# A transformer block on 8 cores: modulation columns in three groups, second x load sooner, later modulation weights loaded from round 1 on

### What does this kernel compute?

```python
ada = silu(c) @ ada_w + ada_b                       # (8, 6*576)
shift_msa, scale_msa, gate_msa, shift_mlp, scale_mlp, gate_mlp = split(ada, 6, axis=1)
h = layernorm(x) * (1 + scale_msa) + shift_msa      # x: (8, 1024, 576)
qkv = h @ qkv_w + qkv_b                             # 576 -> 1728
# reshaped (without a transpose) to n=32 blocks of t=512: "ntkd" einsum,
q, k, v = qkv.reshape(n, t, 3, 16, 36)              # attention is over the 16 heads
attn = softmax(einsum('nthd,ntkd->nthk', q * 36 ** -0.5, k))   # of one token
out = einsum('nthk,ntkd->nthd', attn, v)
x = x + gate_msa * (out @ proj_w + proj_b)
h = layernorm(x) * (1 + scale_mlp) + shift_mlp
x = x + gate_mlp * (gelu(h @ fc1_w + fc1_b) @ fc2_w + fc2_b)   # 576 -> 2304 -> 576
```

### Which lines change?

The 20 columns of the first two modulation vectors are made in three groups of features (0 and 1, 2 and 3, 4), each in a bank of its own, and the last chunk is added in two parts, so that each quarter-0 feature waits for its own group alone. The second x load is issued ahead of the qkv weights' second group, and its statistics and normalisation come two steps sooner. The loads of J0 to J8 are issued in rounds 1 to 5 in place of beside tiles 5 to 15 and rounds 0 to 2; all ten jobs run in rounds 3 to 9; the three gate steps run in rounds 10, 11 and 12 in place of all in round 6. Weight jobs shift with them, and the wait for GpSimd's own jobs goes from round 21 to round 24. VectorE adds chunk 2 before the first normalisation.

```diff
--- before.py
+++ after.py
@@ -47,6 +47,10 @@
 JOBS = W2_FIRST + W2_JOBS
 NT = NQ * TQ
 
+COLUMN_GROUPS = ((0, 2), (2, 4), (4, 5))
+FIRST_COLUMNS = 2 * 128
+
+
 LATE_JOBS = {0: 19, 3: 20, 7: 21, 9: 22, 11: 23, 13: 24, 15: 25}
 LATE_STATISTICS = {1: 1, 10: 2, 17: 3}
 
@@ -61,13 +65,13 @@
 
 TILES_BESIDE = [2, 2, 2, 2, 2, 1, 0, 2, 2, 2, 2, 2, 2, 2, 0, 2, 2, 2, 2, 2, 2, 2, 0, 0, 0, 0, 0, 0, 0, 0, 0, 0]
 HALVES_BESIDE = [0, 0, 0, 0, 0, 0, 0, 0, 0, 0, 0, 0, 0, 0, 0, 0, 0, 0, 0, 0, 0, 0, 1, 1, 1, 1, 1, 1, 1, 1, 0, 1]
-ADA_LOADS = {"U": {5: 0, 7: 5, 9: 1, 11: 6, 13: 2, 15: 7}, "S": {0: 3, 1: 8, 2: 4}}
-ADA_AFTER = {0: "J2", 1: "J7", 2: "W3 J3", 3: "J8", 4: "J4", 5: "J9"}
-GATES_BESIDE = 6
-JOB_AFTER = [7, 8, 9, 14, 16, 18, 20, 29, 30]
+ADA_LOADS = {1: (0, 5), 2: (1, 6), 3: (2, 7), 4: (3, 8), 5: (4,)}
+ADA_AFTER = {1: "W3", 3: "J0", 4: "J5 J1", 5: "J6 J2", 6: "J7", 7: "J3 J8", 8: "J4", 9: "J9"}
+GATES_BESIDE = {10: 0, 11: 1, 12: 2}
+JOB_AFTER = [8, 10, 11, 13, 14, 16, 18, 29, 30]
 NORM_AFTER = 30
 
-BESIDE = ["B2", "", "B3 Y1", "W1", "B4", "L", "B5 L", "L", "B6 L", "L J0", "Y2", "J5", "W2", "J1", "Y3", "J6", ""]
+BESIDE = ["B2", "Y1", "B3 W1", "", "B4", "L", "B5 L", "L", "B6 L", "L", "Y2", "", "W2", "", "Y3", "", ""]
 
 
 TAIL = ("Q32 T31 P0 O30 R0 Q33 P1 O31 F0 Q34 P2 R1 X0 X1 F1 I0 X2 I1 N0 R2 X3 I2 N1 X4 I3 F2 I4 N2 P3 N3 R3 P4 N4 F3 R4 "
@@ -99,7 +103,8 @@
     turned, behind, low = [], [], []
     for i in range(last):
         fills = [("U",) + tiles.pop(0) for _ in range(TILES_BESIDE[i])] + [("P",) + halves.pop(0) for _ in range(HALVES_BESIDE[i])]
-        fills += [("G", n, 0) for n in range(3)] if i == GATES_BESIDE else []
+        if i in GATES_BESIDE:
+            fills.insert(1, ("G", GATES_BESIDE[i], 0))
         copies = [({"U": "H", "P": "R", "G": "D"}[step], a, b) for step, a, b in fills]
         added = [("F", a, b) for step, a, b in behind if step == "R"], [("F", a, b) for step, a, b in copies[:1] if step == "R"]
         chunk = [turned.pop(0)] if turned else []
@@ -343,7 +348,7 @@
             if j < 4:
                 return None, 0
             if j < ADA_JOBS - 1:
-                return None, j - 3
+                return None, j - 3 + (j - 4 == KC - 1)
             if j < W1_FIRST:
                 return {9: 1, 10: 0}.get(j, j - 2), 0
             if j < W2_FIRST:
@@ -373,6 +378,9 @@
         def quarter(c):
             return slice(c * QT, (c + 1) * QT)
 
+        def group_of(k):
+            return next(g for g, (first, end) in enumerate(COLUMN_GROUPS) if first <= k < end)
+
         def features(f):
             return min(P, 3 * D - f * P)
 
@@ -422,6 +430,7 @@
         def fill_bank(*at):
             return fill_banks[at]
 
+        COLUMN_BANKS = (0, 1, BANK_V)
         G_MAIN = 512
         G_COLUMNS = 2 * (D - G_MAIN)
         block = ctx.enter_context(nc.Block())
@@ -513,7 +522,7 @@
 
                         sp.wait_ge(job_done, W2_FIRST - ADA_JOBS)
                         sp.dma_start(tok[:, 0:NT // 2, :], x_rows[:, 0:NT // 2, :]).then_inc(xres_in[0], 16)
-                if step == "S" and a == 2 * GQ + 5:
+                if step == "S" and a == 3 * GQ:
                     sp.wait_ge(own_done, len(own_jobs))
                     for k in range(1, 3):
                         at = slice(2 * k + 2, 2 * k + 4)
@@ -598,17 +607,13 @@
 
                     pool.wait_ge(wq_low, FULL)
                     mask_slot(1)
-                n = a * FT + b if step == "U" else a
-                if n in ADA_LOADS.get(step, ()):
-
-                    if step == "U":
-                        pool.wait_ge(u_low, n)
-                    elif n:
-                        pool.wait_ge(s_mm, n)
-                    pool.wait_ge(ada_acc, KC)
-                    j = ADA_LOADS[step][n]
-                    for rows, src in jobs[j][0]:
-                        pool.dma_start(job_room(j, rows, src), src).then_inc(stage_in[stage_signal(j)], 16)
+                if step == "S" and a in ADA_LOADS:
+
+                    pool.wait_ge(s_mm, a)
+                    pool.wait_ge(ada_acc, KC + 1)
+                    for j in ADA_LOADS[a]:
+                        for rows, src in jobs[j][0]:
+                            pool.dma_start(job_room(j, rows, src), src).then_inc(stage_in[stage_signal(j)], 16)
                 if step == "J" and a < KC and jobs[a][2][1]:
 
                     c = jobs[a][2][1]
@@ -663,10 +668,9 @@
             act.wait_ge(silu_done, 1)
             act.wait_ge(ada_in[0], 16)
             act.activation(ada_sum[:, 0:MSA], ada_stage[:, 0, :], ACT.Copy, scale=silu_c[:, 0:1]).then_inc(ada_acc, 1)
+            act.dma_start(tok[:, TQ:2 * TQ, :], x_blocks[0, TQ:2 * TQ].rearrange("t p d -> p t d")).then_inc(x_in[1], 16)
             for g in range(1, PAIRS):
                 act.dma_start(wq_stage[:, 2 * g:2 * g + 2], qkv_w[:, 2 * g:2 * g + 2]).then_inc(wq_in[g], 16)
-                if g == 2:
-                    act.dma_start(tok[:, TQ:2 * TQ, :], x_blocks[0, TQ:2 * TQ].rearrange("t p d -> p t d")).then_inc(x_in[1], 16)
             act.dma_start(tok[:, 2 * TQ:NT, :], x_blocks[0, 2 * TQ:NT].rearrange("t p d -> p t d")).then_inc(x_in[2], 16)
 
             def high(j, mm, done, bank, c, k, shift, with_bias):
@@ -697,8 +701,8 @@
             high_weights(0)
             for step, a, b in order:
                 if step == "L":
-                    if (a, b) == (0, 0):
-                        act.wait_ge(mods_set, 2)
+                    if a == 0:
+                        act.wait_ge(mods_set, 2 * (group_of(b) + 1))
                     high(a * KC + b, ln1_mm, ln1_high, first_bank(a, b), a, b, SHIFT_MSA, True)
                 if step == "B":
                     high_weights(a)
@@ -753,7 +757,7 @@
                     high(a * KC + b, att_mm, att_high, att_bank(a, b), a, b, None, True)
                 if step == "N":
                     if (a, b) == (0, 0):
-                        act.wait_ge(mods_set, 4)
+                        act.wait_ge(mods_set, 2 * len(COLUMN_GROUPS) + 2)
                     high(a * KC + b, ln2_mm, ln2_high, second_bank(a, b), a, b, SHIFT_MLP, False)
 
             act.wait_ge(f_in, 16)
@@ -830,18 +834,27 @@
                     last = dve.scalar_tensor_tensor(out=wq_l[at], in0=wq_stage[at], scalar=WSCALE, in1=wq_h[at], op0=ALU.mult, op1=ALU.subtract)
                 last.then_inc(wq_low, 1)
 
-            def take_columns(at, src):
-
-                dve.tensor_copy(mods[:, at, :], src[:, 0:KC]).then_inc(mods_set, 1)
-                dve.tensor_scalar(mods[:, at + 1, :], src[:, KC:2 * KC], 1.0, None, ALU.add).then_inc(mods_set, 1)
+            def take_columns(at, src, first=0, end=KC):
+
+                dve.tensor_copy(mods[:, at, first:end], src[:, first:end]).then_inc(mods_set, 1)
+                dve.tensor_scalar(mods[:, at + 1, first:end], src[:, KC + first:KC + end], 1.0, None, ALU.add).then_inc(mods_set, 1)
+
+            def take_group(g):
+
+                dve.wait_ge(mods_mm, g + 1)
+                take_columns(SHIFT_MSA, ps[:, COLUMN_BANKS[g]], *COLUMN_GROUPS[g])
+                dve.wait_ge(mods_set, 2 * (g + 1))
 
             def add_chunk(c):
 
                 r = slice(0, P if c < KF else REM + 1)
                 dve.wait_ge(ada_in[c], 16)
                 dve.wait_ge(ada_acc, c)
-                dve.scalar_tensor_tensor(out=ada_sum[r, 0:MSA], in0=ada_stage[r, c, :], scalar=silu_c[r, c:c + 1], in1=ada_sum[r, 0:MSA],
-                                         op0=ALU.mult, op1=ALU.add).then_inc(ada_acc, 1)
+                total, chunk = (w.rearrange("p (v n) -> p v n", v=2) for w in (ada_sum[r, 0:MSA], ada_stage[r, c, :]))
+                parts = (slice(0, D),) if c < KC - 1 else (slice(0, FIRST_COLUMNS), slice(FIRST_COLUMNS, D))
+                for at in parts:
+                    dve.scalar_tensor_tensor(out=total[:, :, at], in0=chunk[:, :, at], scalar=silu_c[r, c:c + 1], in1=total[:, :, at],
+                                             op0=ALU.mult, op1=ALU.add).then_inc(ada_acc, 1)
 
             dve.wait_ge(x_in[0], 16)
             for t in range(TQ):
@@ -849,17 +862,19 @@
             means(0)
             dve.wait_ge(silu_done, 1)
             add_chunk(1)
+            add_chunk(2)
             normalize(0, tok[:, 0:TQ, :], ln1_norm)
-            for c in range(2, KC):
+            for c in range(3, KC):
                 add_chunk(c)
+            take_group(0)
             low_weights(0)
-            dve.wait_ge(mods_mm, 1)
-            take_columns(SHIFT_MSA, ps[:, BANK_V])
-            dve.wait_ge(mods_set, 2)
+            take_group(1)
 
             for step, a, b in order:
                 if step == "L":
                     j = a * KC + b
+                    if (a, b) == (0, KF - 1):
+                        take_group(2)
                     low_first(j, ln1_high, ln1_part, ln1_low, first_bank(a, b), a, b, SHIFT_MSA)
 
                     if a == 0 and b % 2:
@@ -1025,10 +1040,10 @@
 
         @block.tensor
         def _(pe):
```

(11 more changed lines are left out.)

### What does the profiler show before the change?

How to read it: one execution, slowest core, us unless ns; L and a number is a source line. 1 busy time by engine, 2 the same in 40 slices (tenths; PEclk the granted TensorE clock), 3 DMA queues, 4 the chain that set the end, 5 groups by cost and what they waited for, 6 DMA issues and landing times.

```text
span 489.6 us, 11314 instructions; the slowest of 8 cores (478.6 to 489.6 us)
## 1 busy us (share of the span) xinstructions
PE 421.4 (86%) x3848; PEld 357.2 (73%) x3848; DVE 267.3 (55%) x599; ACT 188.1 (38%) x458; POOL 86.3 (18%) x81
## 2 busy tenths in 40 slices
PE   0477948988997978589789999999999999999995
PEld 0455837866887867467567778888888888888884
DVE  0766854972675676378866655654324442342224
ACT  2143726772776666357733333213111221111110
POOL 4412163221159893000000000000000000000000
PEclk9998987995999899969999999999999999999999
DMA  7995988730299577700300313010000000010001
GB/s 199 319 278 83 214 182 214 144 103 2 66 234 197 142 175 160 220 1 3 97 2 2 98 50 122 1 50 1 2 0 24 27 3 1 1 50 0 2 1 50
DMA packets 32386, 43.10 MB, mean 88 GB/s; under 512 B 3639, under 2 KB 22085, under 8 KB 32202
## 3 DMA queue, kind: packets, MB, share of 16 engines
q1 hardware_dynamic: 26987, 24.53, 20.6%
q0 software_dynamic: 2304, 8.82, 7.2%
q10 hardware_dynamic: 3039, 9.02, 6.3%
HBM read 30.28 MB, written 2.36 MB: 67 GB/s over the span
## 4 chain that ended last, share of the span: by engine, by line
PE 63%; DVE 10%; issue 7%; DMA 7%; ACT 6%; SPq 4%; POOL 1%; DVEq 0%; ACTq 0%; POOLq 0%
PE ps L1231 21%; PE ps L1256 21%; PE ps L1113 9%; PE ps L1201 4%; DMA big<-qkv_out 3%; SPq L471 3%; DMA stage_gates<-biases 2%; DMA tok<-x 2%; PE ps L1048 1%; PE ps L1164 1%; PE ps L1148 1%; PE ps L1035 1%; ACT probs_h L741 1%; DVE w_l L822 1%; DVE qkv_out L875 1%
## 5 line engine op out<-in xcount | busy, mean ns | idle before, releaser
L1256 PE MATMUL ps<-big 128*128 128x288 f16 x864 | 116.3, 286 | 0.0
L1256 PEld LDWEIGHTS ps<-big 128*128 128x128 f16 x864 | 84.4, 98 | 19.6
L766 ACT ACTIVATE big<-ps,f_bias 128x256 f32<-128x256 f32 x72 | 34.0, 474 | 165.4 <-PE ps L1231 162.2
L1113 PE MATMUL ps<-xh,big 128*128 128x256 f16 (+1 forms) x504 | 78.8, 292 | 10.4 <-DVE qkv_out L875 5.2
L984 DVE CAST big<-big 128x256 f16<-128x256 f32 x72 | 21.0, 292 | 102.1 <-ACT big L766 102.1
L1113 PEld LDWEIGHTS ps<-xh,big 128*128 128x128 f16 (+1 forms) x504 | 51.1, 105 | 21.9 <-issue 14.1
L1231 PE MATMUL ps<-xh,w_h 128*128 128x256 f16 x360 | 62.8, 273 | 0.0
L1231 PE MATMUL ps<-xh,w_l 128*128 128x256 f16 x360 | 58.9, 273 | 0.0
L1231 PE MATMUL ps<-xl,w_h 128*128 128x256 f16 x288 | 43.2, 273 | 0.0
L1231 PEld LDWEIGHTS ps<-xh,w_h 128*128 128x128 f16 x360 | 35.2, 98 | 5.8
L1231 PEld LDWEIGHTS ps<-xh,w_l 128*128 128x128 f16 x360 | 35.2, 98 | 4.1
(11 more groups left out here) (135 smaller groups left out, 657.2 us busy)
## 6 DMA issues: line engine op xcount, KB each, us to landing
big<-qkv_out SPq DMA_DIRECT2D x128, 64.0 KB
stage_gates<-L_cond_fc_w SPq DMA_DIRECT2D x9, 576.0 KB, 4.0
big<-L_cond_qkv_w ACTq DMA_DIRECT2D x7, 640.0 KB, 18.8
tok<-L_cond_fc_w POOLq DMA_DIRECT2D x6, 576.0 KB, 6.9
w_l<-L_cond_ada_w ACTq DMA_DIRECT2D x4, 576.0 KB, 11.4
w_l<-L_cond_ada_w POOLq DMA_DIRECT2D x4, 576.0 KB, 7.2
out<-tok SPq DMA_DIRECT2D x3, 576.0 KB, 2.8
tok<-x_blocks ACTq DMA_DIRECT2D x1, 1152.0 KB, 26.2
```

The lines of the kernel that those rows point to most:

```text
L766: act.activation(gelu[:, m % 3, :], ps[:, fc1_bank(m), 0:QT], ACT.Gelu, bias=f_bias[:, m:m + 1], scale=1 / WSCALE).then_inc(gelu_done, 1)
L1113: last = pe.matmul(ps[0:m, bank, 0:QT], wa[:, 0:m], xa[:, quarter(a)], start=(i == 0), stop=(i == PASSES - 1))
L1256: last = pe.matmul(ps[:, 2 * u + k, 0:HALF], ga[:, m % 3, u * P:(u + 1) * P], wa[:, m, k * HALF:(k + 1) * HALF], start=(m == 0 and i == 0) ...
```

### How long did it take before?

| | before |
|---|---|
| median of 3 runs (lowest to highest) | 492.02 us (490.11 to 493.06) |
| the profiled execution | 491.18 us |
| its span, slowest core (all cores) | 489.6 us (478.6 to 489.6) |
| PE busy | 421.4 us, 86% |
| DVE busy | 267.3 us, 55% |
| ACT busy | 188.1 us, 38% |
| POOL busy | 86.3 us, 18% |
| DMA, mean rate | 43.10 MB, 88 GB/s |

### What did the forecast say?

The prediction took the head to be bound by a chain, not by TensorE's rate. Its terms, 3 + 3 + 5 + 1 - 2, took 10 us off, giving 482.5 us, range 477 to 489.

### Faster or slower?

New time over old: 1.008, so slower.

| | before | after |
|---|---|---|
| median (lowest to highest), 9 runs each | 491.14 us (488.65 to 493.52) | 494.58 us (493.57 to 499.2) |
| ratio, 95% interval | | 1.008 (1.0045 to 1.0114) |
| spans of the 8 cores in the profiled execution, mean | 484.2 us | 488.3 us |
| slowest span | 489.6 us | 493.5 us |

The change makes the kernel 0.8% slower, where 482.5 us had been forecast.

A forecast was written before the change was run, and what follows sets the result against it.

The forecast's parts named there:

- The gates, one a round: Score rounds: one gate step a round may return some of the idle 4.4 us of 100 to 120; 1 us off.
- Columns in three groups, 3 us: Head, before the first qkv matmuls: activations and low halves of early features run beside the later columns; 3 us off.
- The second x sooner, 3 us: Head: TensorE's 3.7 us wait for the second x's normalisation goes, as it is ready in time; 3 us off.
- The modulation loads away from the stores, 5 us: Before the first scores: last store's landing drops from 8.77 to about 4 us; 5 us off with the clock's part.
- The work moved into the rounds, 2 us against: Scalings and adds move into rounds with VectorE and ScalarE near 80% busy, second-x loads delay qkv weights; 2 us added.
- The slower side: Rounds: loads collide with stores, late GpSimd weight jobs hold SyncE at round 24, x and weights late; 496 us, chance 0.06.

### Why was the prediction wrong?

The forecast was 482.5 us and a gain; the kernel took 494.58 us against 491.14, ratio 1.008 (1.0045 to 1.0114).

**Main cause.** The change makes one weight load late. The job that splits the second pair of projection weights stands in round 10, but its load may be issued only after the last modulation job, J9, frees the same half of the stage buffer, and J9 was moved from round 5 to round 9. On core 4 J9 ended at 118.54 us; SyncE, which issues in order, had two loads and six stores to issue first, at 0.6 to 0.7 us each and once 1.5, and came to the load at 125.11. It landed 5.8 us later, and ScalarE stood 9.85 us in front of it, with VectorE and TensorE behind. With J9 alone put one round sooner, ScalarE's wait fell from 9.8 to 2.3 us (mean of the cores) and the kernel from 494.58 to 484.57 us, which is 1.3% faster than before (ratio 0.9873, 0.9824 to 0.9922).

**Second cause.** The gates, one a round, were forecast to give 1 us back. They cost instead: with the same weight jobs, the seven rounds that hold them took 52.4 us with a gate step in each of rounds 10, 11 and 12, and 47.0 with all three in round 14. Each split step made TensorE wait 2.1 to 2.4 us for the gates' copy. The granted clock does not explain it: its mean over 110 to 165 us was 0.91 split and 0.89 together. How much of the 5.4 us is the splitting, and how much that rounds 10 to 12 have tiles beside the step and round 14 has none, is not shown.

**The steps one by one.**
- Columns in three groups, 3 us: right in mechanism, and about 2 us in size. The forecast took 32.04 us for the start of the first qkv matmuls; on that core they start at 27.94, and 32.04 is where a long run of them begins. In the mean of the cores the first qkv matmul came at 24.9 us in place of 27.1, and the 28th ended at 33.2 in place of 35.2.
- The second x sooner, 3 us: the wait of 3.7 us did shrink to 0.5, but it did not add to the first. With the columns and x alone changed, the first scores came only from 75.2 to 72.2 us, and TensorE's wait for the stores grew from 8.1 to 10.2 (means of the cores). The stores' issue and landing closed this stretch, and TensorE's time saved ahead of them turned into that wait.
- The modulation loads away from the stores, 5 us: right in mechanism, and a little small in size. The last store landed in 3.35 us, not 8.77, and the first scores came another 6.5 us sooner, which holds also what the jobs behind those loads no longer do there. The head as a whole gave 9.5 us where 11 were summed.
- The work moved into the rounds, 2 us against: this is the step that failed. It priced the moved jobs by their time on the engines and not by the buffer they hold: nothing in the sum asked which load waits for the last of them, and when the job that needs it comes. Putting the last of them one round sooner gave 10.0 us. The second miss is the sign of the gates' term, 1 us for in place of 5.4 against.
- The slower side had been put down to SyncE standing at round 24 for GpSimd's late weight jobs. The steps to rounds 23, 24 and 25 were 3.4, 4.6 and 2.8 us after, against 9.3, 3.9 and 4.1 before; no time was lost there. SyncE's queue did decide it, at rounds 10 to 12. So the number given for that side, 496 us, was near the measured one by luck.
- Not in the sum at all: 5.9 us won in the step to round 23. There VectorE had waited 6.7 us for the residual x (mean of the cores), whose load follows a weight job that the change puts two rounds sooner; the wait was gone on every core of the four kernels with that job in round 18, and there in both with it in round 20. These four also have two other x loads in round 24 in place of 21, so the two moves are not told apart.

The account, in means of the 8 cores: 9.5 us ahead at the first scores, 14.7 ahead at round 11, 24.8 lost in rounds 12 to 14, 5.9 won back in the step to round 23, 4.1 behind at the end. Of the 24.8, 8.8 are the load (from round 11 to 14 the kernel took 39.8 us, and 31.0 with J9 a round sooner); 8.0 are gates that the kernel before had already paid in rounds 7 and 8 (8.2 and 9.6 against 4.0 and 5.8), and the split makes them about 5.4 dearer. The other 2.6 us stay open.

### What carries over to other kernels?

When a job is moved later, follow the buffer it frees: list the next load into it, where that load stands in its queue, and how many rounds lie between that and its use. Here queue and landing together took 12.4 us, from 118.54 to 130.91, and a round is about 5 us. A later use of the whole series can move the wait: with the six weight jobs behind it in six successive rounds, 13 to 18, the kernel took 490.42 us, and ScalarE waited 4.6 us at another load, whose half of the buffer was freed too late for its landing of 7.42 us. Steps that make TensorE wait were cheaper in one round without tiles (47.0 us for seven rounds) than spread over three with tiles (52.4).

### What was not expected of the hardware?

- SyncE's DMA issues take 0.55 to 0.61 us each, one behind the other at 0.6 to 0.7, and they form an unbroken chain from 40 to 61 us after the change. This, with the landing of the last store, and not the tiles, then sets when the first scores can start.
- A 32 KB store's landing depends strongly on what else is in flight: 8.77 us with four of GpSimd's modulation loads and two of SyncE's weight loads beside it (DMA share 0.97 in 65 to 80 us, before), 3.35 us without (share 0.34 in 50 to 65 us, after). A 64 KB store took 8.56 us beside the loads (share 0.99, with the columns and x alone changed).
- The same wait of TensorE was followed by either clock. Behind waits of 2.1 to 3.4 us for the gates' copy, with J9 a round sooner, 9 of 24 tiles ran at the full clock in 1.69 us and the others took 2.2 to 3.2 us. With all gates in one round the tile behind the wait took 3.06 to 3.15 us on every core.
